# Two of the four transposes of an attention unit work on 72 rows or columns and stand last

## The chip, the cores and the metric

The kernel runs on one NeuronCore of one Trainium2 chip. The metric is the device time of one execution in microseconds (us). PE is TensorE (its weight loads are shown apart, as PEld), DVE is VectorE, ACT is ScalarE, POOL is GpSimd, SP is the engine that issues most of the transfers.

## The reference

One transformer block with adaptive layer norm, in float32: four sequences of 256 tokens of width 256, 16 attention heads of width 128, a gated feed-forward part of width 1024. Attention is local: a query sees the keys less than 32 positions away, the first 16 tokens see all and are seen by all.

```
sa, ca, ga, sb, cb, gb = split(silu(c) @ wmod)        # ga, gb kept away from 0
h = layernorm(x) * (1 + ca) + sa
q, k, v = heads(h @ Wq), heads(h @ Wk), heads(h @ Wv)
local = abs(q_pos - kv_pos) < 32
glob = (q_pos < 16) | (kv_pos < 16)
scores = einsum('bhqd,bhkd->bhqk', q, k) * 128 ** -0.5 + where(local | glob, 0, -inf)
attn = softmax(scores, axis=-1)
x = x + ga * (einsum('bhqk,bhkd->bhqd', attn, v) @ Wo)
h = layernorm(x) * (1 + cb) + sb
x = x + gb * ((silu(h @ Wgate.T) * (h @ Wup.T)) @ Wdown.T)
```

## The kernel before

The program is written by hand, engine by engine; the order of each engine's instructions is the order of its code, and semaphores tie them together. There is no scheduler.

Attention runs over 8 pairs of heads. A pair has 8 units (`UNITS`), one for each head and sequence, so there are 64 units, numbered `n` from 0. The first and the last pair are written out, the six between them are one loop on every engine (`Fori`). The tokens are put in another order beforehand: tokens 16 to 143 come first, then tokens 0 to 15, then the rest. So the first 128 queries (query tile 0) reach only the first 176 keys (`REACH` = 128 + 16 + 32), and the first 128 keys are reached only by the first 176 queries. `FAR` = 48 is what lies beyond 128.

Unit `i` of a pair does on PE, in this order: the scores of unit n (L506 to L509), the product of probabilities and values of unit n-2 (`attend`, L523 to L535), the first piece ("chunk") of the q, k, v projections for later, the four transposes of the probabilities of unit n-1 (`transpose_probs`, L512 to L521), a second chunk in some units, and in every second unit the output projection (`project_out`). Every product is made of three matmuls of rounded halves (`halves`, L197 to L202; the operands are high and low parts in fp32r): hi by hi, hi by lo, lo by hi. The transposes are single float32 instructions.

Between the scores and the transposes, DVE masks the scores (L913), ACT takes the exponential (L730), DVE inverts the sums (L921) and POOL scales the probabilities (L292 and L294, the last one sets `softmax_ready`). Behind the transposes, ACT copies the 432 columns that are used to `pT_hi` (L736, it waits for `pT_ready`, which the last of the four sets), DVE makes `pT_lo` (L927), and `attend` waits for `pT_lo`.

A transpose loads a block of `prob` as weights and moves the identity matrix through it; the result lies in one PSUM bank, `pT_bank`. The four blocks, by the lines of before, with the columns of the bank that they write:

- L518: query tile 0, keys 128 to 255, to columns 0 to 127. Keys beyond 175 are never seen from this tile: `prob` holds zeros there from the start, which are never overwritten.
- L519: query tile 1, keys 128 to 255, to columns 128 to 255.
- L520: query tile 0, keys 0 to 127, to columns 256 to 383.
- L521: query tile 1, keys 0 to 127, to columns 384 to 511. Of these ACT and DVE read columns 384 to 431 alone (48 queries).

Of the kernel before, what the change touches and what calls it, by code (L numbers as in the profile page):

```python
# [11 lines left out]
B, S, D = 4, 256, 256  # L12
H, DH = 16, 128
F = 1024
P = 128
# [13 lines left out]

REACH = P + GLOBAL + WINDOW  # L30
FAR = REACH - P

PAIRS = H // 2
UNITS = 2 * B
# [31 lines left out]
def adaln_block_kernel(nc, x, wattn, wffn, wmod, mask, out):  # L66
# [6 lines left out]
    with ctx:  # L73
# [3 lines left out]
        def sem(name):  # L77
            return ctx.enter_context(nc.semaphore(name))
# [3 lines left out]
        ident, cT_row = x_all[:, 0:P], x_all[:, P:HEAD]  # L82
# [56 lines left out]
        pT_bank, oT_bank, out_bank = bank[5], bank[6], bank[7]  # L139
# [42 lines left out]
        pT_ready, pT_hi, pT_lo = sem("pT_ready"), sem("pT_hi"), sem("pT_lo")  # L182
# [239 lines left out]
        def _(pe):  # L422
# [89 lines left out]
            def transpose_probs(n, i):  # L512

                pe.wait_ge(softmax_ready, n + 1)
                if not (isinstance(n, int) and n < 1):
                    pe.wait_ge(pT_lo, n)
                pr = prob[:, i % 2, :, :]
                pe.transpose(pT_bank[:, 0:P], pr[:, 0, P:S], ident[:, :])  # L518
                pe.transpose(pT_bank[:, P:S], pr[:, 1, P:S], ident[:, :])  # L519
                pe.transpose(pT_bank[:, S:S + P], pr[:, 0, 0:P], ident[:, :])  # L520
                pe.transpose(pT_bank[:, S + P:2 * S], pr[:, 1, 0:P], ident[:, :]).then_inc(pT_ready, 1)  # L521

            def attend(n, c0, i):  # L523

# [49 lines left out]
            def pair_of_heads(pair, first_pair, last_pair):  # L574
                for i in range(UNITS):
                    n = UNITS * pair + i
                    seg = i // 4
                    c0 = 2 * CHUNKS * pair + CHUNKS * seg

                    c_seg = 0 if last_pair else seg  # L580
                    c_base, c_pair, c_half = 2 * CHUNKS * pair + CHUNKS * (c_seg + 1), pair + c_seg, 1 - c_seg
                    chunks, early = chunks_of(i, first_pair, last_pair)
                    scores(n, c0, i)
                    if first_pair and i == 0:
                        pe.wait_ge(mod_copied, 1)
                        modulation(2, bank[7])
                        pe.wait_ge(hT_ready, B)
                    if not (first_pair and i < 2):
                        attend(n - 2, c0 if i % 4 > 1 else c0 - CHUNKS, (i - 2) % UNITS)
                    for c in chunks[:early]:  # L590
                        chunk(c_base + c, c_pair, c_half, c)
                    if not (first_pair and i == 0):
                        transpose_probs(n - 1, i - 1)
                    if first_pair and i == 2:
                        pe.wait_ge(mod_copied, 2)
                        transpose_modulation(bank[7])
                    for c in chunks[early:]:
                        chunk(c_base + c, c_pair, c_half, c)
                    if i % 2 == 0 and not (first_pair and i < 4):

                        project_out(B * pair + (i - 4) // 2, n - 2, pair if i >= 4 else pair - 1, i)
                    if last_pair and i == 7:
                        transpose_rows(1, 0)
# [6 lines left out]
            last_chunks = 2 * CHUNKS * PAIRS - CHUNKS  # L610
            attend(n_end - 2, last_chunks, UNITS - 2)
            transpose_probs(n_end - 1, 1)
            project_out(B * PAIRS - 2, n_end - 2, PAIRS - 1, 0)

# [482 lines left out]
```

## Time and profile before

| what | value |
|---|---|
| median of 3 runs | 400.21 us (399.99 to 400.86) |
| the profiled execution's own time | 400.69 us |
| its span, first to last instruction | 398.9 us |
| mean granted TensorE clock over the span | 0.987 |
| PE busy | 387.0 us, 97% of the span |
| share of PE in the chain that ended last | 90% |

The rows are those of one profiled execution. Starts are counted from the first instruction. A matmul's shown duration holds the way through the array, so durations of neighbours overlap; what one matmul costs in a row of matmuls is the step from its start to the next one's start, and so it is with weight loads. Ends of matmuls are modelled. "idle" in brackets is idle time of that engine ahead of the row and what ended it; gaps below 0.15 us are not listed.

### The profile page before, as it was taken

The page shows a single profiled execution, that of the slowest core. Times are in us where ns is not written, and L with a number is a line of the kernel's source. Part 1 is how long each engine was busy: PE and PEld are TensorE (multiplying, and loading weights), DVE is VectorE, ACT ScalarE, POOL GpSimd, SP SyncE. Part 2 cuts the span into 40 slices and gives each one's busy share as a digit, 9 for nine tenths or more (in the row PEclk, how much of TensorE's full clock was granted, in tenths as well). Part 3 has the DMA queues.
Part 4 walks back from the last instruction along what each step waited for, and adds up shares of the span by engine and source line. Part 5 has one row for each costly group of instructions (what it writes and reads, how often), then busy time and mean ns, then how long its engine had stood idle before and what let it go on. Part 6 is the DMA issues. An engine that isn't in the chain of part 4 may idle for free.

```text
span 398.9 us, 8610 instructions
## 1 busy us (share of the span) xinstructions
PE 387.0 (97%) x2826; PEld 359.7 (90%) x2826; DVE 254.7 (64%) x811; ACT 200.8 (50%) x541; POOL 188.3 (47%) x280
## 2 busy tenths in 40 slices
PE   7989999999999999999999999999999699999996
PEld 5568999999899999999999999999999599999996
DVE  5756666666666666666666666666767867752543
ACT  2565655555555555555555555555555434142420
POOL 1448675564256436525653554366347455322340
PEclk9899999999999999999999999999999889999999
DMA  8600103000300200030003000210130000000001
GB/s 277 240 2 1 28 2 119 2 26 3 117 12 15 82 36 26 0 118 0 26 0 118 0 26 22 96 26 0 41 104 4 2 2 0 2 29 0 28 1 54
DMA packets 6944, 16.82 MB, mean 42 GB/s; under 512 B 772, under 2 KB 1932, under 8 KB 6796
## 3 DMA queue, kind: packets, MB, share of 16 engines
q1 hardware_dynamic: 6768, 15.50, 11.9%
q10 hardware_dynamic: 156, 1.06, 0.8%
q8 instruction: 12, 0.20, 0.2%
q14 instruction: 8, 0.07, 0.1%
HBM read 15.50 MB, written 1.06 MB: 41 GB/s over the span
## 4 chain that ended last, share of the span: by engine, by line
PE 90%; DVE 3%; ACT 2%; DMA 2%; POOL 1%; issue 1%; SPq 0%; DVEq 0%
PE bank L200 27%; PE bank L201 27%; PE bank L202 27%; PE bank L518 2%; PE bank L519 2%; PE bank L520 2%; PE bank L521 2%; DMA wmod_sb<-in_wmod 2%; PE bank L440 1%; ACT haff L680 1%; PE bank L432 0%; POOL acc L351 0%; ACT hT_hi L684 0%; PE bank L458 0%; DVE qkT_lo L901 0%
## 5 line engine op out<-in xcount | busy, mean ns | idle before, releaser
L730 ACT ACTIVATE prob<-prob,nmax 128x176 f32<-128x176 f32 (+1 forms) x128 | 59.9, 468 | 87.8 <-DVE nmax L913 87.8
L292 POOL TENSOR_TENSOR prob<-prob,rinv 128x176 f32<-128x176 f32 x64 | 30.7, 480 | 129.5 <-DVE rinv L921 129.5
L927 DVE TENSOR_TENSOR pT_lo<-bank,pT_hi 128x432 fp32r<-128x432 f32 x64 | 38.9, 608 | 31.1 <-ACT pT_hi L736 31.1
L200 PE MATMUL bank<-hT_hi,wqk_hi 128*128 128x512 f32 x126 | 52.6, 418 | 0.9 <-POOL hT_lo L327 0.9
L201 PE MATMUL bank<-hT_lo,wqk_hi 128*128 128x512 f32 x126 | 49.5, 393 | 0.0
L901 DVE TENSOR_TENSOR qkT_lo<-bank,qkT_hi 128x512 fp32r<-128x512 f32 x64 | 43.8, 685 | 8.9 <-ACT qkT_hi L723 8.9
L202 PE MATMUL bank<-hT_hi,wqk_lo 128*128 128x512 f32 x126 | 49.4, 392 | 0.0
L736 ACT ACTIVATE pT_hi<-bank 128x432 fp32r<-128x432 f32 x64 | 33.8, 529 | 25.7 <-PE bank L521 25.7
L723 ACT ACTIVATE qkT_hi<-bank 128x512 fp32r<-128x512 f32 x64 | 38.0, 594 | 11.4 <-PE bank L202 10.4
L913 DVE CUSTOM_DVE_ANT_0 prob<-bank,mask_sb 128x176 f32<-128x176 f32 (+1 forms) x128 | 43.6, 378 | 0.1
L921 DVE RECIPROCAL rinv<-rsum 128x2 f32<-128x2 f32 x64 | 10.6, 166 | 47.1 <-ACT prob L730 47.0
L200 PE MATMUL bank<-wo_hi,oT_hi 128*128 128x256 f32 x128 | 38.7, 302 | 0.0
L200 PE MATMUL bank<-wv_hi,hT_hi 128*128 128x256 f32 x128 | 38.0, 297 | 0.2 <-DVE qkT_lo L901 0.2
L200 PE MATMUL bank<-pT_hi,v_hi 128*128 128x256 f32 (+1 forms) x128 | 34.3, 268 | 2.8 <-DVE pT_lo L927 2.8
L200 PE MATMUL bank<-hT_hi,wffn_hi 128*128 128x256 f32 x128 | 36.7, 287 | 0.1
L201 PE MATMUL bank<-wo_lo,oT_hi 128*128 128x256 f32 x128 | 36.4, 284 | 0.0
L202 PE MATMUL bank<-wo_hi,oT_lo 128*128 128x256 f32 x128 | 36.4, 284 | 0.0
L201 PE MATMUL bank<-hT_lo,wffn_hi 128*128 128x256 f32 x128 | 36.2, 283 | 0.0
L202 PE MATMUL bank<-hT_hi,wffn_lo 128*128 128x256 f32 x128 | 36.2, 283 | 0.0
L201 PE MATMUL bank<-wv_lo,hT_hi 128*128 128x256 f32 x128 | 36.1, 282 | 0.0
L202 PE MATMUL bank<-wv_hi,hT_lo 128*128 128x256 f32 x128 | 36.1, 282 | 0.0
L201 PE MATMUL bank<-pT_lo,v_hi 128*128 128x256 f32 (+1 forms) x128 | 35.9, 281 | 0.0
(128 smaller groups left out, 1220.2 us busy)
## 6 DMA issues: line engine op xcount, KB each, us to landing
wqk_raw<-in_wattn SPq DMA_DIRECT2D x8, 512.0 KB, 4.5
wffn_raw<-in_wffn SPq DMA_DIRECT2D x8, 384.0 KB, 3.3
wv_raw<-in_wattn SPq DMA_DIRECT2D x8, 256.0 KB, 4.6
wo_raw<-in_wattn SPq DMA_DIRECT2D x8, 256.0 KB, 2.6
wmod_sb<-in_wmod SPq DMA_DIRECT2D x3, 512.0 KB, 7.8
gates_bc<-gates_scratch ACTq DMA_DIRECT2D x1, 1024.0 KB, 5.2
out<-acc SPq DMA_DIRECT2D x8, 128.0 KB, 1.9
x_all<-in_x SPq DMA_DIRECT2D x1, 512.0 KB, 8.7
```

The lines of the kernel that those rows point to most:

```text
L200: pe.matmul(psum, a_hi, b_hi, start=first, stop=False)
L201: pe.matmul(psum, a_hi, b_lo, start=False, stop=False)
L202: return pe.matmul(psum, a_lo, b_hi, start=False, stop=last)
L292: pool.tensor_tensor(prob[:, r, 0, 0:REACH], prob[:, r, 0, 0:REACH], rinv[:, r, 0:1].broadcast_to([P, REACH]), ALU.mult)
L518: pe.transpose(pT_bank[:, 0:P], pr[:, 0, P:S], ident[:, :])
L723: act.activation(dst, ps[:, :], ACT.Copy).then_inc(chunk_hi, 1)
L730: act.activation(p, p, ACT.Exp, bias=nmax[:, i % 2, t:t + 1], scale=-1.0, accum_out=rsum[:, i % 2, t:t + 1]).then_inc(exp_done, 1)
L736: act.activation(pT[0][:, :, :].rearrange("p a b -> p (a b)")[:, 0:S + REACH], pT_bank[:, 0:S + REACH], ACT.Copy).then_inc(pT_hi, 1)
L901: dve.tensor_tensor(lo, ps[:, :], f(hi), ALU.subtract).then_inc(chunk_lo, 1)
L913: dve.tensor_tensor_reduce(out=prob[:, i % 2, t, 0:width], in0=score_bank[i % 2][:, t * S:t * S + width], in1=mask_sb[:, t * REACH:t * REA ...
L921: dve.reciprocal(rinv[:, i % 2, :], rsum[:, i % 2, :]).then_inc(rinv_ready, 1)
L927: dve.tensor_tensor(lo, pT_bank[:, 0:S + REACH], f(hi), ALU.subtract).then_inc(pT_lo, 1)
```

## The change

`SMALL` is 48 + 24 = 72. L518's transpose goes from the first to the last place of the four. What was L521 takes 72 query rows of `prob` instead of 128 and a 72 by 72 identity, and writes 72 columns of the bank. What was L518 loads 72 key columns of `prob` (128 to 199) instead of 128, still moves the whole identity, and writes 72 partitions of the bank; in unit 0 it keeps all 128, so that the zeros get into the other 56 partitions, which later units leave as they are. The semaphore `pT_ready` goes with the last place. All else stays, and the number of instructions too.

```diff
 FAR = REACH - P
+
+SMALL = FAR + FAR // 2
...
                 pr = prob[:, i % 2, :, :]
-                pe.transpose(pT_bank[:, 0:P], pr[:, 0, P:S], ident[:, :])
+                far_keys = P if isinstance(n, int) and n < 1 else SMALL
                 pe.transpose(pT_bank[:, P:S], pr[:, 1, P:S], ident[:, :])
                 pe.transpose(pT_bank[:, S:S + P], pr[:, 0, 0:P], ident[:, :])
-                pe.transpose(pT_bank[:, S + P:2 * S], pr[:, 1, 0:P], ident[:, :]).then_inc(pT_ready, 1)
+                pe.transpose(pT_bank[:, S + P:S + P + SMALL], pr[0:SMALL, 1, 0:P], ident[0:SMALL, 0:SMALL])
+                pe.transpose(pT_bank[0:far_keys, 0:P], pr[:, 0, P:P + far_keys], ident[:, :]).then_inc(pT_ready, 1)
```

The lines below the diff move by three: L519, L520, L521 and L518 of before are L521, L522, L523 and L524 of the changed kernel (`halves` moves by two, to L202 to L204). In the built program all four transposes keep the full array tile of 128 by 128, before and after; the only instructions with a smaller tile are those of L440 (128 by 32) and L450 (32 by 128), in both kernels.

PE in the loop over pairs, first unit, before: behind the last two matmuls of a chunk stand the four transposes (`x_all` holds the identity), and then the output projection. Shapes are those of the output.

```order
L201 MATMUL bank<-hT_lo,wqk_hi 128x512
L202 MATMUL bank<-hT_hi,wqk_lo 128x512
L518 MATMUL bank<-x_all,prob 128x128 [waits pT_lo,softmax_ready]
L519 MATMUL bank<-x_all,prob 128x128
L520 MATMUL bank<-x_all,prob 128x128
L521 MATMUL bank<-x_all,prob 128x128
L542 ISA [waits wo_split,oT_lo]
L200 MATMUL bank<-wo_hi,oT_hi 128x256 [waits outp_added]
```

The last of them sets `pT_ready` (L521). The same place on PE in the changed kernel:

```order
L203 MATMUL bank<-hT_lo,wqk_hi 128x512
L204 MATMUL bank<-hT_hi,wqk_lo 128x512
L521 MATMUL bank<-x_all,prob 128x128 [waits pT_lo,softmax_ready]
L522 MATMUL bank<-x_all,prob 128x128
L523 MATMUL bank<-x_all,prob 128x72
L524 MATMUL bank<-x_all,prob 72x128
L545 ISA [waits wo_split,oT_lo]
L202 MATMUL bank<-wo_hi,oT_hi 128x256 [waits outp_added]
```

The first of the four still carries the wait; the two with a 72 now stand third and fourth, and the same instruction follows. PE in the second unit of the first pair (the transposes of unit 0), changed kernel:

```order
L204 MATMUL bank<-qkT_hi,qkT_lo 128x256
L521 MATMUL bank<-x_all,prob 128x128 [waits softmax_ready]
L522 MATMUL bank<-x_all,prob 128x128
L523 MATMUL bank<-x_all,prob 128x72
L524 MATMUL bank<-x_all,prob 128x128
L202 MATMUL bank<-hT_hi,wqk_hi 128x512 [waits chunk_lo]
```

Here the last one keeps its 128 columns, and only the third is smaller.

## Rows read from the trace of the kernel before

**Rows 1.** The page, busy time, share of the span and instructions of each engine.

```profile
PE 387.0 (97%) x2826; PEld 359.7 (90%) x2826; DVE 254.7 (64%) x811; ACT 200.8 (50%) x541; POOL 188.3 (47%) x280
```

**Rows 2.** The page, chain that ended last, shares of the span by engine.

```profile
PE 90%; DVE 3%; ACT 2%; DMA 2%; POOL 1%; issue 1%; SPq 0%; DVEq 0%
```

**Rows 3.** Stretches: length, busy us (instructions) by engine, PEclk, DMA share, GB/s.

```profile
20.00:311.60 291.60, 290.26 (x2122) 269.87 (x2120) 193.18 (x639) 165.02 (x474) 151.38 (x241) 1.00 0.11 36
311.60:315.30 3.70, 1.26 (x11) 1.13 (x10) 3.42 (x14) 0.74 (x3) 2.00 (x4) 1.00 0.00 0
315.30:322.10 6.80, 5.43 (x26) 4.91 (x25) 3.94 (x12) 4.27 (x11) 3.44 (x4) 0.50 0.00 0
```

**Rows 4.** Groups by form, PE: one of the four transposes, count, busy us, mean ns.

```profile
L521 PE MATMUL bank<-x_all,prob 128*128 128x128 f32 x64 | 17.6, 275 | 0.0
```

**Rows 5.** Timeline of PEld in the loop: start us, us, line, operation, out<-in, count.

```profile
156.49 0.14 PEld L518 LDWEIGHTS bank<-x_all,prob 128*128 128x128 f32 x1
156.72 0.14 PEld L519 LDWEIGHTS bank<-x_all,prob 128*128 128x128 f32 x1
156.82 0.14 PEld L520 LDWEIGHTS bank<-x_all,prob 128*128 128x128 f32 x1
156.93 0.14 PEld L521 LDWEIGHTS bank<-x_all,prob 128*128 128x128 f32 x1
157.04 0.19 PEld L200 LDWEIGHTS bank<-wo_hi,oT_hi 128*128 128x128 f32 x1
```

**Rows 6.** Timeline of PE: the small transposes of L450 and what follows.

```profile
36.03 0.40 PE L450 MATMUL bank<-x_all,mod_rows 4*128 4x4 f32 x4
36.37 0.50 PE L200 MATMUL bank<-hT_hi,wqk_hi 128*128 128x512 f32 x1
36.70 0.40 PE L201 MATMUL bank<-hT_lo,wqk_hi 128*128 128x512 f32 x1
```

**Rows 7.** Timeline of PEld, same place, weight loads of the transposes and of L450.

```profile
35.44 0.14 PEld L518 LDWEIGHTS bank<-x_all,prob 128*128 128x128 f32 x1
35.50 0.14 PEld L519 LDWEIGHTS bank<-x_all,prob 128*128 128x128 f32 x1
...
35.73 0.14 PEld L521 LDWEIGHTS bank<-x_all,prob 128*128 128x128 f32 x1
36.03 0.32 PEld L450 LDWEIGHTS bank<-x_all,mod_rows 4*128 4x128 f32 x4 [0.17 <-issue]
```

**Rows 8.** L440, float32 matmuls that move 512: timeline of PE; durations min/median/max.

```profile
25.49 1.88 PE L440 MATMUL bank<-wmod_sb,silu_c 128*4 128x512 f32 x4
...
L440 PE MATMUL bank<-wmod_sb,silu_c x8: 592/796/1061, 11.5 to 26.8; 128*4 128x512 f32 x8
```

**Rows 9.** Timeline in the loop, POOL, DVE, PEld: what the transposes and attend wait for.

```profile
152.46 0.48 POOL L294 TENSOR_SCALAR prob<-prob,rinv 128x256 f32<-128x256 f32 x1
...
157.91 0.61 DVE L927 TENSOR_TENSOR pT_lo<-bank,pT_hi 128x432 fp32r<-128x432 f32 x1 [0.40 <-ACT pT_hi L736]
...
159.15 0.19 PEld L200 LDWEIGHTS bank<-pT_hi,v_hi 128*128 128x128 f32 x1
```

**Rows 10.** Timeline in the last pair, unit 56: last transpose, ACT's copy, attend's load.

```profile
290.17 0.27 PE L521 MATMUL bank<-x_all,prob 128*128 128x128 f32 x1
...
291.10 0.51 ACT L736 ACTIVATE pT_hi<-bank 128x432 fp32r<-128x432 f32 x1
...
292.32 0.19 PEld L200 LDWEIGHTS bank<-pT_hi,v_hi 128*128 128x128 f32 x1
```

**Rows 11.** The chain that ended last, where it leaves PE: start us, us, what.

```profile
307.51 0.14 PE bank L202
307.67 0.61 ACT v_hi L723
```

**Rows 12.** Timeline of PE in the stretch of clock 0.50: two transposes.

```profile
319.49 0.42 PE L519 MATMUL bank<-x_all,prob 128*128 128x128 f32 x1
319.71 0.42 PE L520 MATMUL bank<-x_all,prob 128*128 128x128 f32 x1
```

## Prediction

> **What bounds the kernel now.** Read the busy times first, then the chain. PE is busy for 97% of the span and holds 90% of the chain that ended last; no other engine comes over 64% [rows 1, 2]. The stretches say where that holds: from 20.0 to 311.6 us PE is busy for 290.26 of 291.60 us at the full granted clock (2.4 GHz), so there the time is the sum of PE's steps. From 311.6 to 315.3 it is busy for 1.26 of 3.70 us and waits for others, and from 315.3 to 322.1 the granted clock is 0.50 (1.2 GHz) [rows 3]. The chain leaves PE at 307.65, when ACT and then DVE work on the last chunk and the layer norm [rows 11]. So what PE saves before about 307.7 us comes straight off the end, what it saves between there and some 318 us is waited away, and what it saves later counts again.
>
> **What a transpose costs now.** Its shown duration, 275 ns in the mean [rows 4], is no cost, since neighbours overlap. The weight loads of four neighbours and of the matmul behind them start at 156.72, 156.82, 156.93 and 157.04 (three steps, L519 to L200): 0.32 / 3 = 0.107 us a step [rows 5]. What sets this step is either the load or the move. It is hardly the load of 128 columns alone: at 35.44 the first transpose of a group is loaded, and the next one's load begins 0.06 us later [rows 7]. The move fits: L440 moves 512 float32 rows, four matmuls in 1.88 us of which the last shows 0.592, so (1.88 - 0.592) / 3 = 0.43 us a step, 0.84 ns a row [rows 8]; times 128 that is 0.107 us, the step itself. The other end is L450: four transposes with 128-column loads that move only 4 rows. Their loads fill 0.32 us, of which one takes 0.14: (0.32 - 0.14) / 3 = 0.060 us a step [rows 7].
>
> **The change part by part.** (1) *The third transpose moves 72 rows.* Its step becomes the larger of 72 x 0.84 ns = 0.060 us and of the floor that L450 shows, 0.060 us: I take 0.060, a gain of 0.047 us. The bounds are 0 (the array takes a step of 0.107 whatever moves) and 0.047 (nothing in the trace is below 0.060). (2) *The fourth loads 72 columns.* That load lies beside the 72-row move. With a load of 128 columns the floor of 0.060 would hold already, so I give it nothing of its own. It matters if load and move of these transposes follow one another instead of overlapping: then 0.107 is 128 columns and 128 rows, and 72 and 72 make 0.060 again. Either way the step between the two is 0.060. The fourth still moves 128 rows, and the load beside that is the next matmul's full one, as now: no gain there. (3) *The order.* The same first wait stands ahead of the four, `pT_ready` still goes with the last one, and ACT reads nothing earlier: nothing. (4) *Unit 0* keeps 128 columns in the last place; its third transpose is smaller too, and by L450's rows its step is the same 0.060.
>
> Now the places. Of 64 groups, those of units 0 to 60 end before 307.7 us. Three of these gain nothing: in the last pair the chunks run out, and PE waits for the copies of units 56, 58 and 60. For unit 56 the last transpose ends at about 290.4, ACT takes its copy up only at 291.10, behind its own queue, and attend's load follows at 292.32 [rows 10]; a transpose that ends earlier only makes PE wait longer there (units 58 and 60 show the same). Units 61 and 62 lie in the stretch in which PE waits. Unit 63 lies in the slow-clock stretch, where a transpose's step is 319.71 - 319.49 = 0.22 us [rows 12], and gains twice as much, 0.09 us. Sum: 58 x 0.047 + 0.09 = 2.8 us.
>
> Is anything late next in the loop? POOL ends the probabilities at 152.46 + 0.48 = 152.94 and they are loaded at 156.49: 3.5 us of slack, of which a group takes 0.05 [rows 5, 9]. Attend's load at 159.15 comes 0.63 us behind the end of `pT_lo` at 158.52 [rows 9], and the PE work between the last transpose and attend is not changed, so this slack stays. So PE goes on as the bound, and the cover that the gain needs is there.
>
> The profiled execution took 400.69 us, 1.8 over its span; less 2.8 it is 397.9. The median of the runs shown lies 0.48 below that execution, and the same gain gives 400.21 - 2.8 = 397.4 us.
>
> **The rivals.** *(a) The array is switched to another mode: slower.* The trace has two kinds of instructions on less than the whole array, and both cost time at their borders. From the last full transpose at 35.73 to L450's first load there are 0.30 us instead of 0.107: 0.19 more. Behind L450 the modelled ends are 36.43, 36.87 and 37.10: 0.44 us for a 512-row matmul whose like takes 0.23, so 0.21 more [rows 6, 7]. If 72 rows are handled as 4 are, each group pays 0.40 us, in and out; if the 72-column load is a mode of its own too, three borders or 0.60. With 61 groups that is 61 x (0.40 - 0.047) = 21.5 us, or 33.7 us: 421.7 to 434 us. It decides from 0.047 us a group on. Against it stands that the built program gives both instructions the full 128 by 128 tile, and L440 and L450 smaller ones. The Trainium skill, TensorEngine Tiling (Array Packing), Key Properties, says that changing the tiling mode (not just the tile) drains TensorE, and its Overview counts dimensions up to 64 as small. 
>
> *(b) The step does not shrink: no change.* The only rows of a short step are those of L450, with 4 rows loaded and 4 moved in a smaller tile. If full-tile transposes take 0.107 us whatever they move, because something of fixed length sets the step, the time stays at 400.2. Against it: 0.84 ns a row gives 0.107 exactly, too neat for a fixed cost.
>
> *(c) It shrinks by less.* On a straight line between 4 rows (0.060) and 128 rows (0.107), 72 rows cost 0.060 + 0.047 x 68 / 124 = 0.086 us, a gain of 0.021: 58 x 0.021 + 0.04 = 1.3 us, 398.9 us. A floor that lies some 0.025 higher in the full tile would look alike.
>
> *(d) The slow-clock stretch moves.* PE's wait around 312 us stands ahead of the 6.8 us at 0.50 [rows 3]. If the stretch comes earlier against the work, it covers more waiting and less work, and the other way round. Of it, 318 to 322.1 is work without waiting, some 4 us that would take half as long at full clock; so this is worth up to 2 us either way. It is no case of its own, but widens the range: I allow 1.1 us below, which is also a little more than the 0.87 us between the runs shown.
>
> **How the numbers follow.** My forecast, 2.8 us less and 397.4 us, has a chance of 0.74; (c) 0.08; (b) 0.09; (a) 0.09. About 0.2%, 0.8 us, is what a measurement of this kernel can tell from no change. Faster is the forecast and (c): 0.82. Same is (b): 0.09. Slower is (a): 0.09. The range leaves out (a) and (b), 0.18, and holds the forecast and (c) with a little on both sides: 397.4 - 1.1 = 396.3 to 398.9 + 0.3 = 399.2 us.
>
> **What would show it.** In the timeline of PEld in the loop, the step from the 72-row load (L523) to the 72-column load (L524), then to the next matmul, and the two before: 0.107, 0.107, 0.060, 0.107 in the order of the starts of the moves, where before there were four of 0.107. PE should stay busy without a listed gap up to about 305 us, the chain should leave PE some 2.7 us earlier than 307.65, and POOL's and ACT's groups should keep their durations. A step of 0.107 would show (b), one near 0.086 (c). Steps of 0.3 at the borders of the two small transposes would show (a). I am wrong in the places, not in the step, if the step is 0.060 and the gain still below 2 us: then a wait has appeared on PE in the loop, on `softmax_ready` or `pT_lo`, or the slow-clock stretch has grown.

## The result, and the profile after

The changed kernel took 396.49 us in the median, beside 400.1 us for the kernel before: the ratio is 0.9901, 95% interval 0.9876 to 0.9926. Against the 400.21 us of the runs shown ahead that is 396.2 us. A second comparison (`e10_after_again`, below) gave 0.9924, 0.9894 to 0.9953, which is 397.2 us. So the change gains 3.0 to 4.0 us by the two ratios and 3.2 and 3.6 us by the medians. Forecast were 2.8 us, with 3.9 us as the end of the range: the first ratio passes that end by less than 0.1 us, the second stays inside.

The stretches of the changed kernel, cut where those of [rows 3] were cut (length, busy us and instructions of PE, PEld, DVE, ACT, POOL, granted clock, DMA share, GB/s):

```profile
20.00:307.93 287.93, 286.60 (x2120) 266.69 (x2118) 192.78 (x638) 165.01 (x474) 151.43 (x241) 1.00 0.11 37
307.93:311.63 3.70, 1.25 (x11) 1.10 (x10) 3.42 (x14) 0.77 (x3) 2.00 (x4) 1.00 0.00 0
311.63:318.46 6.83, 5.41 (x26) 4.91 (x25) 3.91 (x12) 4.27 (x11) 3.45 (x4) 0.50 0.00 0
```

The first stretch, in which PE is the bound, is 3.67 us shorter with two PE instructions fewer in it; PE is as full as before. The stretch in which PE waits and the one at clock 0.50 have the same length and the same work. They begin 3.7 us earlier and are not otherwise changed.

The chain that ended last leaves PE for ACT at the same chunk as in [rows 11], 3.65 us earlier (start us, us, what):

```profile
303.87 0.13 PE bank L204
304.02 0.61 ACT v_hi L726
```

The weight loads of a group in the loop, which answer to [rows 5] (start us, us):

```profile
154.83 0.14 PEld L522 LDWEIGHTS bank<-x_all,prob 128*128 128x128 f32 x1
154.94 0.14 PEld L523 LDWEIGHTS bank<-x_all,prob 72*128 72x128 f32 x1
155.05 0.12 PEld L524 LDWEIGHTS bank<-x_all,prob 128*72 128x72 f32 x1
155.11 0.19 PEld L202 LDWEIGHTS bank<-wo_hi,oT_hi 128*128 128x128 f32 x1
155.22 0.19 PEld L203 LDWEIGHTS bank<-wo_lo,oT_hi 128*128 128x128 f32 x1
```

A load starts when the move ahead of it starts (L522's move, too, starts at 154.94), so the step of a transpose is read one load later: L522 holds the array from 154.94 to 155.05, the 72-row move of L523 from 155.05 to 155.11, and L524, which moves 128 rows again, from 155.11 to 155.22. One step of four went from 0.11 to 0.06. To the nanosecond, in the median of 50 groups, the starts of L523 and L524 are 66 ns apart and their modelled ends 64; before, the step was 108 to 109.

The groups by form tell how often (PE, count, busy us, mean ns; [rows 4] is the answer of before):

```profile
L524 PE MATMUL bank<-x_all,prob 128*72 128x128 f32 x63 | 17.3, 275 | 0.0
L523 PE MATMUL bank<-x_all,prob 72*128 72x72 f32 x64 | 14.7, 229 | 0.0
```

Of what came before the first transpose a part of the difference is chance. The transposes of unit 0 start here in the changed kernel:

```profile
30.50 0.33 PE L521 MATMUL bank<-x_all,prob 128*128 128x128 f32 x1 [0.29 <-POOL prob L296]
```

In the trace of before the same row stands at 30.86, and in a second trace of the same kernel (`e9_before_again`) here:

```profile
31.35 0.33 PE L518 MATMUL bank<-x_all,prob 128*128 128x128 f32 x1 [0.31 <-POOL prob L294]
```

Nothing ahead of this point is changed, and it moves by half a microsecond between two executions of one program. The granted clock of the first 20 us goes with it. In `before`, e9 and e11 (columns as above):

```profile
0.00:20.00 20.00, 16.58 (x64) 10.89 (x65) 12.74 (x57) 7.51 (x13) 5.42 (x11) 0.91 0.75 257
0.00:20.00 20.00, 17.81 (x62) 12.00 (x63) 12.33 (x55) 7.08 (x13) 5.43 (x11) 0.83 0.74 257
0.00:20.00 20.00, 16.10 (x68) 11.40 (x69) 14.44 (x60) 8.00 (x14) 5.46 (x11) 1.00 0.76 257
```

Over all 13 traces, the first transpose of unit 0 stands at 31.3 and 31.5 us where that clock is 0.83 (e9, e3), at 30.2 to 30.9 us where it is 0.91 (nine traces), and at 29.7 and 29.8 us where it is 1.00 (e11, e5).

So I compare from this transpose's load to the end of the last matmul: 364.8 and 365.0 us in the two traces of before, 361.46 us in both traces of the changed kernel. That is a gain of 3.35 to 3.5 us, free of the start. It is not free of the slow-clock stretch around 315 us. In `before` and in both traces of the changed kernel unit 63's first transpose stands 3.9 us behind the start of that stretch, so 3.35 us is the cleaner figure; in e9 it stands 3.6 us behind, and the time from unit 63 to the end is 76.60 us instead of 76.46.

### The profile page after: what moved, and what is told of

It is laid out like the page before. It is cut to its first block, busy times and chain, and to the rows that moved or that the text cites. A ratio compares the mean times of both kernels' runs of the same rounds, so it can differ in the third digit from the quotient of the medians.

```text
span 395.2 us, 8610 instructions
## 1 busy us (share of the span) xinstructions
PE 383.6 (97%) x2826; PEld 356.7 (90%) x2826; DVE 254.6 (64%) x811; ACT 200.8 (51%) x541; POOL 188.4 (48%) x280
## 4 chain that ended last, share of the span: by engine, by line
PE 90%; DVE 5%; ACT 2%; POOL 1%; issue 1%; DMA 1%; DVEq 0%
PE bank L202 28%; PE bank L203 27%; PE bank L204 27%; PE bank L521 2%; PE bank L524 2%; PE bank L522 2%; PE bank L523 1%; PE bank L442 1%; DMA x_all<-in_x 1%; ACT haff L683 1%; DVE stats L822 1%; DVE root L843 0%; POOL acc L353 0%; DVE root L844 0%; ACT hT_hi L687 0%
## 5 line engine op out<-in xcount | busy, mean ns | idle before, releaser
L202 PE MATMUL bank<-hT_hi,wqk_hi 128*128 128x512 f32 x126 | 52.4, 416 | 0.9 <-POOL hT_lo L329 0.9
L204 PE MATMUL bank<-hT_hi,wqk_lo 128*128 128x512 f32 x126 | 49.4, 392 | 0.0
L202 PE MATMUL bank<-wo_hi,oT_hi 128*128 128x256 f32 x128 | 38.7, 302 | 0.0
L202 PE MATMUL bank<-wv_hi,hT_hi 128*128 128x256 f32 x128 | 37.9, 296 | 0.2 <-DVE qkT_lo L904 0.2
L202 PE MATMUL bank<-pT_hi,v_hi 128*128 128x256 f32 (+1 forms) x128 | 34.4, 269 | 2.8 <-DVE pT_lo L930 2.8
L202 PE MATMUL bank<-hT_hi,wffn_hi 128*128 128x256 f32 x128 | 36.7, 287 | 0.1
L204 PE MATMUL bank<-wo_hi,oT_lo 128*128 128x256 f32 x128 | 36.2, 283 | 0.0
L204 PE MATMUL bank<-hT_hi,wffn_lo 128*128 128x256 f32 x128 | 36.2, 283 | 0.0
L204 PE MATMUL bank<-wv_hi,hT_lo 128*128 128x256 f32 x128 | 36.2, 283 | 0.0
```

Source lines behind the costliest of these rows:

```text
L202: pe.matmul(psum, a_hi, b_hi, start=first, stop=False)
L204: return pe.matmul(psum, a_lo, b_hi, start=False, stop=last)
```

## The experiments

The table holds all runs. "Step" is what the 72-row move (or what stands in its place) occupies, from modelled ends, in ns; "loop" is the mean time of four units, worked out from the starts of the first transpose's load of units 7 and 51, 44 units apart, to the nanosecond; "from unit 0" is the time defined above.

| kernel | step, ns | loop, us | from unit 0, us | ratio to before, 95% interval |
|---|---|---|---|---|
| before; again (e9) | 109 | 18.567; 18.567 | 364.8; 365.0 | |
| changed; again (e10) | 64 | 18.341; 18.341 | 361.5; 361.5 | 0.9901 (0.9876 to 0.9926); 0.9924 (0.9894 to 0.9953) |
| e1, move of 72 alone | 65 | 18.367 | 361.6 | 0.9917 (0.9893 to 0.9940) |
| e2, load of 72 alone | 109 | 18.547 | 364.6 | 0.9998 (0.9974 to 1.0022) |
| e3, order alone | 109 | 18.563 | 364.9 | 0.9991 (0.9967 to 1.0015) |
| e4, both in the places of before | 64 | 18.527 | 364.4 | 1.0003 (0.9982 to 1.0024) |
| e5, 64 for 72 | 202 | 19.386 | 378.4 | 1.0320 (1.0279 to 1.0362) |
| e6, 104 for 72 | 92 | 18.547 | 364.5 | 0.9990 (0.9970 to 1.0010) |
| e7, 66 for 72 | 60 | 18.320 | 361.2 | 0.9905 (0.9878 to 0.9933) |
| e8, before with DVE later | 109 | 18.567 | 364.6 | 1.0020 (0.9997 to 1.0043) |
| e11, both in the middle | 65 | 18.373 | 362.2 | 0.9911 (0.9876 to 0.9946) |

### Which half of the edit gains: e1 and e2

`e1_move72` loads all 128 columns for the last transpose in every unit:

```diff
-                far_keys = P if isinstance(n, int) and n < 1 else SMALL
+                far_keys = P
```

> The third transpose moves 72 rows, the last one loads all 128 columns again. Theory M (the moved rows set the step, at 0.84 ns a row with a floor near 0.06): the step from the third to the last stays at the 0.064 to 0.066 of the changed kernel, and the time is that of the changed kernel, about 3.3 to 3.7 us below before. Theory S (load and move of a transpose follow one another): the step is (128 + 72) / 2.4 GHz = 0.083, so the gain in steps is 0.025 a group, some 1.5 us.

`e2_load72` moves all 128 rows in the third:

```diff
-                pe.transpose(pT_bank[:, S + P:S + P + SMALL], pr[0:SMALL, 1, 0:P], ident[0:SMALL, 0:SMALL])
+                pe.transpose(pT_bank[:, S + P:2 * S], pr[:, 1, 0:P], ident[:, :])
```

> The third transpose moves all 128 rows, the last one loads 72 columns. Theory M: all steps are 0.108, the load is hidden beside the move, and nothing is gained in steps; only what the new order or phase gives can show, under 1 us. Theory S: the step from the third to the last is 0.083 and some 1.5 us are gained. By the page's rule that a load costs its columns at 1.2 GHz (the Trainium skill, TensorE: Matmul & The Clock Gate, LDWEIGHTS) the step would be 0.060 and all of the gain would be here.

Weight loads of e1 (start us, us); the last step is that of the 72-row move:

```profile
155.51 0.14 PEld L523 LDWEIGHTS bank<-x_all,prob 72*128 72x128 f32 x1
155.62 0.14 PEld L524 LDWEIGHTS bank<-x_all,prob 128*128 128x128 f32 x1
155.68 0.19 PEld L202 LDWEIGHTS bank<-wo_hi,oT_hi 128*128 128x128 f32 x1
```

The same of e2, where the third moves 128 rows beside a load of 72 columns:

```profile
156.36 0.14 PEld L523 LDWEIGHTS bank<-x_all,prob 128*128 128x128 f32 x1
156.47 0.11 PEld L524 LDWEIGHTS bank<-x_all,prob 128*72 128x72 f32 x1
156.57 0.19 PEld L202 LDWEIGHTS bank<-wo_hi,oT_hi 128*128 128x128 f32 x1
```

In e1 the step is 0.06 with a full load of 128 columns beside it; in e2 it stays at 0.11 with a load of 72. So theory M holds and S (0.083 in both) falls: the moved rows set the step, the load lies hidden under them. The Trainium skill, TensorE: Matmul & The Clock Gate, LDWEIGHTS, gives a load its columns divided by 1.2 GHz, from which I estimate 107 ns for 128; e1's row disagrees for these float32 transposes, since such a load fits into 65 ns. The edit that gains is the move. The 72-column load changes no step of the group, but the loop is a little shorter with it: by 0.021 us for four units from before to e2, and by 0.026 us from e1 to the changed kernel, 0.3 to 0.4 us over all units and too little for the ratios to show. The 361.6 of e1 beside the 361.5 of the changed kernel hide this: in e1 unit 63 stands 4.6 us behind the start of the slow-clock stretch instead of 3.9, and from there to the end it takes 76.07 us instead of 76.39.

### The order and the place: e3, e4 and e11

`e3_order` is the changed kernel with 128 in both places; only the order differs from before.

```diff
-                far_keys = P if isinstance(n, int) and n < 1 else SMALL
+                far_keys = P
...
-                pe.transpose(pT_bank[:, S + P:S + P + SMALL], pr[0:SMALL, 1, 0:P], ident[0:SMALL, 0:SMALL])
+                pe.transpose(pT_bank[:, S + P:2 * S], pr[:, 1, 0:P], ident[:, :])
```

> All four transposes keep 128 rows and columns; only the order is that of the changed kernel (the far keys of query tile 0 come last). If the 0.6 us by which the loop of the changed kernel gained more than its steps came from the order, it shows here: 0.6 us below before and a loop period some 0.05 us under 18.567 us for four units. If it came from the small transposes or from where the other matmuls fall in time, the time is that of before within 0.3 us and the period is 18.567.

The order alone does nothing: ratio 0.9991 with 1 inside the interval, and 18.567 us for four units from the third group of four units counted from unit 3 on (the first two were 0.02 and 0.04 us shorter).

`e4_old_places` puts the 72-column load first and the 72-row move last:

```diff
+                pe.transpose(pT_bank[0:far_keys, 0:P], pr[:, 0, P:P + far_keys], ident[:, :])
                 pe.transpose(pT_bank[:, P:S], pr[:, 1, P:S], ident[:, :])
                 pe.transpose(pT_bank[:, S:S + P], pr[:, 0, 0:P], ident[:, :])
-                pe.transpose(pT_bank[:, S + P:S + P + SMALL], pr[0:SMALL, 1, 0:P], ident[0:SMALL, 0:SMALL])
-                pe.transpose(pT_bank[0:far_keys, 0:P], pr[:, 0, P:P + far_keys], ident[:, :]).then_inc(pT_ready, 1)
+                pe.transpose(pT_bank[:, S + P:S + P + SMALL], pr[0:SMALL, 1, 0:P], ident[0:SMALL, 0:SMALL]).then_inc(pT_ready, 1)
```

> The two small transposes stand in the places of before: the 72-column load first, the 72-row move last of the four. Theory M: the last step is then bound by the next matmul's full load beside it, 0.107 to 0.11 as now, so the step from the last transpose to the next matmul shrinks by little (0.112 to about 0.107) and the gain is under 0.5 us. If small transposes gain wherever they stand, it is the gain of the changed kernel, 3.3 us or more.

Its matmuls at the end of a group (PE, start us, us, so that start plus duration is the modelled end):

```profile
156.17 0.27 PE L523 MATMUL bank<-x_all,prob 128*128 128x128 f32 x1
156.28 0.23 PE L524 MATMUL bank<-x_all,prob 72*128 72x72 f32 x1
156.31 0.37 PE L202 MATMUL bank<-wo_hi,oT_hi 128*128 128x256 f32 x1
```

The ends are 156.44, 156.51 and 156.68. The small move ends 0.07 behind its neighbour, as it should, and the next matmul 0.17 behind it instead of 0.12: what the move saves (45 ns in the median) the following matmul gives back (49 ns). The weight load of that matmul is not a transpose's but one of the product, and it still takes 0.11 us to the next load (PEld):

```profile
156.28 0.19 PEld L202 LDWEIGHTS bank<-wo_hi,oT_hi 128*128 128x128 f32 x1
156.39 0.19 PEld L203 LDWEIGHTS bank<-wo_lo,oT_hi 128*128 128x128 f32 x1
```

That such a load is the bound behind a short move can be read from the kernel before too, where `attend` has matmuls of 176 rows behind one of 256:

```profile
150.18 0.28 PE L202 MATMUL bank<-pT_hi,v_lo 128*128 128x256 f32 x1
150.30 0.25 PE L200 MATMUL bank<-pT_hi,v_hi 128*128 128x176 f32 x1
150.38 0.28 PE L201 MATMUL bank<-pT_lo,v_hi 128*128 128x176 f32 x1
150.50 0.27 PE L202 MATMUL bank<-pT_hi,v_lo 128*128 128x176 f32 x1
```

The ends are 150.46, 150.55, 150.66 and 150.77: a 176-row matmul ends 0.09 behind one of 256 rows, whose longer move lies over its load, but 0.11 behind another of 176 rows. So the place is half of the change: the short move gains ahead of another transpose, whose load fits under it (e1), and not ahead of a matmul of the product, whose load takes 0.11. Of the gain 0.04 us in four units of the loop is left (18.527), which the ratio does not show.

`e11_middle` has the two small ones in second and third place:

```diff
-                pe.transpose(pT_bank[:, S:S + P], pr[:, 0, 0:P], ident[:, :])
                 pe.transpose(pT_bank[:, S + P:S + P + SMALL], pr[0:SMALL, 1, 0:P], ident[0:SMALL, 0:SMALL])
-                pe.transpose(pT_bank[0:far_keys, 0:P], pr[:, 0, P:P + far_keys], ident[:, :]).then_inc(pT_ready, 1)
+                pe.transpose(pT_bank[0:far_keys, 0:P], pr[:, 0, P:P + far_keys], ident[:, :])
+                pe.transpose(pT_bank[:, S:S + P], pr[:, 0, 0:P], ident[:, :]).then_inc(pT_ready, 1)
```

> The changed kernel with the two small transposes in second and third place and the full transpose of query tile 0, keys 0 to 127, last. Every step should have the value that it has in the changed kernel: 0.065 between the two small ones, 0.108 elsewhere. Theory M then gives the time of the changed kernel. If the surplus depends on where the short step falls among PE's own matmuls, the period lies up to 0.05 us off 18.340 us, while the step itself is unchanged.

Its weight loads (start us, us):

```profile
154.24 0.14 PEld L522 LDWEIGHTS bank<-x_all,prob 72*128 72x128 f32 x1
154.34 0.12 PEld L523 LDWEIGHTS bank<-x_all,prob 128*72 128x72 f32 x1
154.41 0.14 PEld L524 LDWEIGHTS bank<-x_all,prob 128*128 128x128 f32 x1
154.52 0.19 PEld L202 LDWEIGHTS bank<-wo_hi,oT_hi 128*128 128x128 f32 x1
```

The short step is there, 154.34 to 154.41, and the time is that of the changed kernel within the intervals. The loop is 0.03 us longer than the changed kernel's (18.373), with the same four steps: this belongs to the surplus below.

### The size: e5, e6 and e7

Each has one edit, the number:

```diff
-SMALL = FAR + FAR // 2
+SMALL = 64
```

> The changed kernel with 64 instead of 72: the built program then gives the third transpose a tile of 64 by 128 and the fourth one of 128 by 64. If a change of tile costs what it cost around L450 and L440 (about 0.2 us a border), a group has three borders, 0.6 us, and 61 groups make 0.6 x 61 - 0.045 x 61 = 34 us: about 434 us. If half arrays switch without cost, the time is that of the changed kernel, 396 to 397 us.

> The changed kernel with 104 instead of 72. If the moved rows set the step at 0.84 ns each, it is 104 x 0.84 = 0.087 to 0.090 us, a gain of 0.020 a group. On a straight line from 4 rows (0.060) to 128 (0.108) it would be 0.099, a gain of 0.009.

> The changed kernel with 66 instead of 72, the smallest even number that keeps the full tile. If the moved rows still set the step, it falls from 0.065 to 0.060 or less and 0.3 us are gained on the changed kernel. If a floor of about 0.062 sets it, as the steps of L450 with 4 rows suggest, it falls by 0.002 or 0.003 and the time is that of the changed kernel.

With 66, 72, 104 and 128 moved rows the step is 60, 64, 92 and 109 ns: it follows the rows at about 0.8 ns each down to 66, where it stands at the 0.060 us of L450's rows; whether it would fall below that no run shows. The loads of e7 and then of e6:

```profile
155.01 0.14 PEld L523 LDWEIGHTS bank<-x_all,prob 66*128 66x128 f32 x1
155.12 0.11 PEld L524 LDWEIGHTS bank<-x_all,prob 128*66 128x66 f32 x1
155.18 0.19 PEld L202 LDWEIGHTS bank<-wo_hi,oT_hi 128*128 128x128 f32 x1
```

```profile
156.15 0.14 PEld L523 LDWEIGHTS bank<-x_all,prob 104*128 104x128 f32 x1
156.26 0.13 PEld L524 LDWEIGHTS bank<-x_all,prob 128*104 128x104 f32 x1
156.35 0.19 PEld L202 LDWEIGHTS bank<-wo_hi,oT_hi 128*128 128x128 f32 x1
```

e6 is a half miss: the step is the expected 0.09, but of its 17 ns the fourth transpose and the matmul behind it (in units where its move is 256 rows long) give back about 12, and no gain can be measured (0.9990). e7 is the best version by the trace, 361.2 us from unit 0 against 361.5; in time it can't be told from the changed kernel (0.9905 and 0.9901).

With 64 the program takes part of the array, and the time goes up by 3.2%. PE in e5 (start us, us):

```profile
161.30 0.27 PE L522 MATMUL bank<-x_all,prob 128*128 128x128 f32 x1
161.50 0.27 PE L523 MATMUL bank<-x_all,prob 64*128 64x64 f32 x1
161.71 0.30 PE L524 MATMUL bank<-x_all,prob 128*64 128x128 f32 x1
161.76 0.36 PE L202 MATMUL bank<-wo_hi,oT_hi 128*128 128x256 f32 x1
```

Ends: 161.57, 161.77, 162.01, 162.12. The first two distances are 0.20 and 0.24 where full-tile transposes of 128 rows have 0.11, the third is 0.11. Against the changed kernel, whose third step is 0.064, a group pays 0.26 us for its borders, and the loop shows the same: (19.386 - 18.341) / 4 = 0.261 us a unit. The short move pays a part of it back, so that (19.386 - 18.567) / 4 = 0.205 us are left against before. Expected were 0.6 us. Rival (a) is real and it decides between 64 and 66; my price for it, taken from the surroundings of L440 and L450, was 2.3 times too high.

### What the gain has beyond the step: e8, e9 and e10

The loop of the changed kernel is 18.567 - 18.341 = 0.226 us shorter in four units. The third transposes make 4 x 0.045 = 0.18 of it, the fourth ones take 4 x 0.003 back; some 0.06 us, 0.015 a unit, are left. By the modelled ends, averaged place by place over five rounds of eight units, they lie in other matmuls, in about equal parts in two places: the 256-row matmuls of the output projection take 115 to 118 instead of 119 to 121 ns a step, and some 512-row matmuls of the chunks 227 instead of 230 to 235 ns. Others gain or lose up to 9 ns and nearly cancel.

> The kernel before once more, for a second trace. If the loop period belongs to the program, it is 18.567 us for four units again; if it differs from execution to execution by the 0.02 to 0.05 us that the changed kernel gained beyond its steps, it can be anything from 18.50 to 18.57 us.

> The changed kernel once more. If the surplus belongs to the program: a loop period of 18.340 us again, and 3.3 to 3.7 us below before. If it belongs to the execution: a period of 18.34 to 18.40 us, and some 2.8 us below before.

First transposes of units 7 and 51 in the changed kernel:

```profile
62.89 0.14 PEld L521 LDWEIGHTS bank<-x_all,prob 128*128 128x128 f32 x1
...
264.64 0.14 PEld L521 LDWEIGHTS bank<-x_all,prob 128*128 128x128 f32 x1
```

The same in the kernel before, e9:

```profile
64.13 0.14 PEld L518 LDWEIGHTS bank<-x_all,prob 128*128 128x128 f32 x1
...
268.37 0.14 PEld L518 LDWEIGHTS bank<-x_all,prob 128*128 128x128 f32 x1
```

To the nanosecond 44 units take 201.753 us in both traces of the changed kernel (e10 is the second) and 204.233 in both of before: the surplus belongs to the program, not to an execution. `e8_dve_later` asks whether it comes from where the matmuls fall against the other engines' work:

```diff
-        turn = sb("turn", [P, 1])
+        turn = sb("turn", [P, 3])
...
-                    dve.memset(turn[:, :], 0.0)
+                    for j in range(3):
+                        dve.memset(turn[:, j:j + 1], 0.0)
```

> The kernel before with two more tiny memsets (0.06 us each) on DVE in each unit, ahead of the masking: PE's instructions are the same, all of DVE's work behind comes about 0.1 us later against PE, which has 0.6 us of slack there. If the surplus of the changed kernel (0.05 us in four units, in steps of the chunks' 512-row matmuls that went from 235 to 227 ns) comes from where the matmuls fall against the work of DVE and ACT, the loop period of 18.567 us moves by some 0.02 to 0.05 us here too, up or down. If it does not depend on them, the period stays at 18.567 us; the time stays within 0.3 us of before either way, but for the last pair, whose waits grow.

Units 7 and 51 of e8:

```profile
63.02 0.14 PEld L518 LDWEIGHTS bank<-x_all,prob 128*128 128x128 f32 x1
...
267.25 0.14 PEld L518 LDWEIGHTS bank<-x_all,prob 128*128 128x128 f32 x1
```

204.23 us: the loop of before, unmoved. But the edit moved the other engines much less than the expected 0.1 us. In before, the masking of a unit and the first transpose ahead of it:

```profile
156.72 0.27 PE L518 MATMUL bank<-x_all,prob 128*128 128x128 f32 x1
159.64 0.34 DVE L913 CUSTOM_DVE_ANT_0 prob<-bank,mask_sb 128x176 f32<-128x176 f32 x1
```

The same unit in e8, with the low part of the transposed probabilities between them:

```profile
156.08 0.27 PE L518 MATMUL bank<-x_all,prob 128*128 128x128 f32 x1
157.28 0.61 DVE L927 TENSOR_TENSOR pT_lo<-bank,pT_hi 128x432 fp32r<-128x432 f32 x1 [0.38 <-ACT pT_hi L736]
159.03 0.34 DVE L913 CUSTOM_DVE_ANT_0 prob<-bank,mask_sb 128x176 f32<-128x176 f32 x1
```

The masking starts 2.95 instead of 2.92 us behind the transpose. In the median over 40 units the masks, exponentials and probabilities come 0.016 us later, and the copies that wait for PE (`pT_lo` stands 1.20 us behind, 1.19 in [rows 9]) not at all. So e8 does not test a shift of 0.1 us: it shows that one of 0.016 us on the way to the probabilities leaves the loop as it is. Only the last pair grew (units 55 to 63 by 0.6 us; why is not shown).

What is shown is that the surplus changes with PE's own sequence: 0.06 us in four units in the changed kernel, some 0.03 in e1, 0.02 in e2 whose step is not changed at all. Whether where the matmuls fall against the other engines' work has a part in it, and what fixes a 512-row step at 227 or 235 ns, stays open.

## Why the prediction came out too small

The sum had the right mechanism and the right places. One term was too small, 58 x 0.047, because it left every other matmul's step as it was.

- **What bounds the kernel.** Right. PE is as full after as before, and its saving up to 304 us comes through: the chain leaves PE 3.65 us earlier, of which 0.37 is the start.
- **The step of the third transpose.** Forecast 0.060 us and a gain of 0.047, measured 0.064 to 0.066 and 0.045. The rate of L440's rows was the right guide; that the floor from L450 lay at the same 0.060 was not needed, and no run shows whether it holds for the full tile (e7 stands at it, with 66 rows).
- **The load of 72 columns and the order: nothing.** Right for the steps of the group (e2, e3). The 0.02 us that the loop gains with the load belongs to the surplus.
- **The last pair.** Forecast were 3 gains out of units 55 to 60, 0.14 us; the trace has 34.00 and 33.84 us from the first transpose of unit 55 to that of unit 63, 0.16 less. Unit 63 was forecast to gain 0.09 at the lower clock:

```profile
316.07 0.33 PE L523 MATMUL bank<-x_all,prob 72*128 72x72 f32 x1
316.19 0.42 PE L524 MATMUL bank<-x_all,prob 128*72 128x128 f32 x1
```

  The step is 0.12 instead of the 0.22 of [rows 12].
- **"58 x 0.047": the term that was mis-sized.** It counts the steps of the transposes and puts the steps of all other matmuls at no change, without a reason. From unit 3 to unit 55 the changed kernel takes 237.20 us instead of 240.12: 2.92 us in 52 units, 0.056 a unit, where the forecast had 0.047. The transposes themselves gave 0.042 of that (third and fourth together), so the step that failed is that the other matmuls cost what they cost: they gave 0.014 a unit, 0.7 us over these 52 units. From unit 0 to the end 3.35 to 3.5 us are gained, not 2.8. Where the 0.014 comes from stays open (e8).
- **The start.** What a comparison of medians shows beyond that lies ahead of unit 0, or in where the slow-clock stretch falls. In the profiled pair the start gave 0.37 us, and the median of the changed kernel alone differs by 0.47 us between the two comparisons (396.49 and 396.96). The runs that were only timed left no trace, so this part can't be split further for them. That the first ratio ends just beyond the range and the second inside it is chance; that the gain in the traces is 0.55 us or more above the forecast is not.
- **The slow-clock stretch (rival d).** The 1.1 us that I allowed below were meant for it, and the surplus and the start used them up. Between before and the changed kernel it did not move against the work (3.9 us ahead of unit 63 in both), and that was luck: it lies 3.2 us ahead of it in e11 and 4.6 us in e1, and the time from unit 63 to the end goes from 76.72 to 76.07 us with it.
- **The rivals.** (a) does not hold at 72 and does at 64, at 0.26 us a group. (b) and (c) fall by the step of 64 ns.

## What to carry to other kernels

A float32 transpose in a row of matmuls cost its moved rows here, about 0.8 ns each between 66 and 128 rows, and its own load was hidden under the move ahead of it, even under one of 64 ns. So shorten the move, and stand the short move ahead of another transpose: ahead of a matmul of the product, whose load takes 0.11 us, the same two small transposes gave back what they saved. Keep the sizes above 64: at 64 the tile changes, and its borders cost nearly six times what the shorter move gives. When PE is the bound, compare traces from the first changed instruction on, look where the slow-clock stretches fall, and do not trust a sum of steps to better than some 15 ns a unit: the neighbours' steps move too. And when an experiment is to shift an engine's work, measure the shift in its trace before reading the result.

## What the runs showed that I had not expected

- A change of tile costs 0.26 us for a group with three borders: against the changed kernel the third step is 202 instead of 64 ns, the fourth 230 instead of 112, the next matmul's hardly longer. The rows around L440 and L450 suggested 0.2 us a border; why those are dearer is not shown.
- The loop of a given program repeats to the nanosecond in separate traces (18.567 and 18.567, 18.341 and 18.341 us for four units), while the start ahead of it differs from execution to execution with the granted clock there: the first transposes stand between 29.7 us (e11) and 31.5 us (e3).
- The times of four units, once the loop repeats, are not just any: 18.320, 18.340, 18.373, 18.400 (e1, by turns with 18.340), 18.527, 18.547, 18.567, and 19.380 and 19.393 us (e5, by turns) are all whole multiples of 6.667 ns, to within 1 ns. What sets this grid is not shown.
- With 104 rows the shorter step was there (92 ns) and next to nothing of it came through: of a saving of 17 ns a group some 12 were given back in the two instructions behind.
